# First recurrence stage of a decoder kernel, rebuilt as an unrolled pipeline over groups

## The edit

The token shift moves from DVE to PE: every weight is split into a part for h and a part for the token before (ACT scales both once, at the start), and a projection takes both parts, the second with h read one token earlier from a tile that has a zero column in front. A projection so has twice the matmuls. The tail of a group (norm of the recurrence's output, gate, output projection, add to x) runs within the next group's program instead of its own, with statistics of its own and two tiles for r. The loops of this stage become straight code. The sum of the eight factors moves from POOL to PE, after the first group of the second sublayer, with ACT taking it out of PSUM. The nine loads of the second layer count on one semaphore, and each of its users waits for all nine. The recurrence's vector program is cut into five functions, used again in the eighth sublayer in the old order, with one more wait. The diff, cut to its core:

```diff
+        rwkv_hT = LATE[:, GB * D:GB * D + SHIFTED_N].rearrange("p (c j t) -> p c j t", c=KC, j=GB)
+        rwkv_w_last = bits[:, :].bitcast(F32)[:, 0:3 * KC * D]
...
+        rwkv_r = [wkv_r, LATE[:, 3 * GB * D:4 * GB * D].rearrange("p (c j t) -> p c j t", c=KC, j=GB)]
+        rwkv_ln = wkv_pp
...
-            dve.tensor_scalar(mix_less1, cols[:, a:b], -1.0, None, ALU.add).then_inc(o.sem, o.one())
+            dve.tensor_scalar(mix_rest, cols[:, a:b], -1.0, 1.0, ALU.mult, ALU.add).then_inc(S["rwkv_mix_ready"], 1)
+            dve.memset(rwkv_hT[:, :, :, 0:1].rearrange("p c j t -> p (c j) t"), 0.0).then_inc(S["rwkv_mix_ready"], 1)
             dve.wait_ge(S["first_x_loaded"], 16)
-            two = lambda t: t.rearrange("p c j t -> p c (j t)")
-
-            def shifted(g):
-
-                dve.wait_ge(S["hT_ready"], hT_count(0, g))
-                h8 = hT[:].rearrange("p c j t -> p (c j) t")
-                d8 = rwkv_diff.rearrange("p c j t -> p (c j) t")
-                dve.tensor_tensor(d8[:, :, 1:T], h8[:, :, 1:T], h8[:, :, 0:T - 1], ALU.subtract).then_inc(o.sem, o.one())
-                dve.tensor_copy(d8[:, :, 0:1], h8[:, :, 0:1]).then_inc(o.sem, o.one())
-                dve.wait_ge(o.sem, o.now())
-
-            def mixed(n):
-
-                for c in range(KC):
-                    ins = dve.scalar_tensor_tensor(flat(rwkv_mix["kvr"[n]][:, c]), flat(rwkv_diff[:, c]),
-                                                   mix_less1[:, KC * n + c:KC * n + c + 1], flat(hT[:, c]),
-                                                   ALU.mult, ALU.add)
-                ins.then_inc(S["rwkv_mixed"], 1)
+
+            def x_of(g):
+                return lambda j: x[:, g * GB + j, :]
+
+            def wkv_out(j):
+                return bank2(2 + j // 2)[:, j % 2, :]

             def added(g):
                 for pair in range(2):
                     dve.wait_ge(S["rwkv_out"], g * 2 + (pair + 1))
                     add_to_x(dve, g, pair, bank2(6 + pair)).then_inc(S["x_done"], 2)

-            def group(g, first=False, last=False):
-
-                xg = lambda j: x[:, (g + 1) * GB + j, :]
-
-                def next_stats():
-                    if not first:
-                        added(g - 1)
-                    if not last:
-                        norm_stats_vector(dve, o, xg)
-
-                def next_norm():
-                    if last:
-                        summary_context_vector(dve, o)
-                    else:
-                        norm_apply_vector(dve, 0, g + 1, xg, lambda j: h[:, j, :], "h_ready")
-
+            def out_stats_of(g):
+
+                dve.wait_ge(S["wkv_psum"], g + 1)
+                for j in range(GB):
+                    dve.bn_stats(out_stats[:, j, :], wkv_out(j)).then_inc(o.sem, o.one())
+                dve.wait_ge(o.sem, o.now())
+                carry_wait(dve)
+                for j in range(GB):
+                    ins = dve.bn_aggr(out_mv[:, j, :], out_stats[:, j, :])
+                ins.then_inc(S["rwkv_out_stats"], 1)
+
+            def out_normed(g):
+
+                dve.wait_ge(S["rwkv_out_rstd"], g + 1)
+                for j in range(GB):
+                    ins = dve.tensor_scalar(rwkv_normed[:, j, :], wkv_out(j), out_mv[:, j, 0:1], out_rstd[:, j:j + 1],
+                                            ALU.subtract, ALU.mult)
+                ins.then_inc(S["rwkv_n"], 1)
+
+            def gate_halved(g):
+
+                r = flat(rwkv_r[g % 2])
+                dve.wait_ge(S["rwkv_kvr"], g * 3 + 3)
+                dve.tensor_scalar(r, r, 0.5, 0.5, ALU.mult, ALU.add).then_inc(o.sem, o.one())
+
+            def gated(g):
+
+                r = flat(rwkv_r[g % 2])
+                dve.wait_ge(o.sem, o.now())
+                dve.wait_ge(S["rwkv_ln"], g * 2 + 2)
+                dve.tensor_tensor(r, r, flat(rwkv_ln), ALU.mult).then_inc(S["rwkv_gated"], 1)
+
+            norm_vector(dve, o, 0, 0, x_of(0), lambda j: h[:, j, :], "h_ready")
+            dve.wait_ge(S["x_loaded"], 16)
+            for g in range(G):
+                last = g == G - 1
                 dve.wait_ge(S["rwkv_kvr"], g * 3 + 1)
-                wkv_vector(dve, o, g, two(wkv_k), two(wkv_v), "first0", False, v_ready=g * 3 + 2, next_stats=next_stats,
-                           next_norm=next_norm)
+                wkv_peaks_vector(dve, o, wkv_two(wkv_k))
+                if g >= 2:
+                    added(g - 2)
+                wkv_args_vector(dve, o, wkv_two(wkv_k), "first0", False)
+                if not last:
+                    dve.wait_ge(S["hT_psum"], (turned(0) * G + g) * KC + KC)
+                    norm_stats_vector(dve, o, x_of(g + 1))
+                if g:
+                    out_stats_of(g - 1)
+                if not last:
+                    norm_apply_vector(dve, 0, g + 1, x_of(g + 1), lambda j: h[:, j, :], "h_ready")
+                wkv_den_vector(dve, o, g)
+                if g:
+                    out_normed(g - 1)
+                wkv_sums_vector(dve, o, wkv_two(wkv_v), v_ready=g * 3 + 2)
+                if g:
+                    gate_halved(g - 1)
+                if last:
+                    summary_context_vector(dve, o)
+                wkv_numerator_vector(dve, o, g)
+                if g:
+                    gated(g - 1)
                 if last:
                     summary_state_vector(dve, o)
-                else:
-                    shifted(g + 1)
-                    mixed(0)
-
-                dve.wait_ge(S["wkv_psum"], g + 1)
-                wkv_out = lambda j: bank2(2 + j // 2)[:, j % 2, :]
-                norm_stats_vector(dve, o, wkv_out)
-                if last:
-                    summary_vector(dve, o)
-                else:
-                    mixed(1)
-                norm_apply_vector(dve, 0, g, wkv_out, lambda j: rwkv_normed[:, j, :], "rwkv_n", 1)
-
-                dve.wait_ge(S["rwkv_kvr"], g * 3 + 3)
-                dve.tensor_scalar(flat(wkv_r), flat(wkv_r), 0.5, 0.5, ALU.mult, ALU.add).then_inc(o.sem, o.one())
-                if not last:
-                    mixed(2)
-                dve.wait_ge(o.sem, o.now())
-                dve.wait_ge(S["rwkv_ln"], g * 2 + 2)
-                dve.tensor_tensor(flat(wkv_r), flat(wkv_r), flat(wkv_e2), ALU.mult).then_inc(S["rwkv_gated"], 1)
-
-            layernorm_vector(dve, o, 0, 0)
-            shifted(0)
-            for n in range(3):
-                mixed(n)
-            dve.wait_ge(S["x_loaded"], 16)
-            group(0, first=True)
-            with dve.Fori(1, G - 1) as g:
-                o.loop(g - 1, 22)
-                group(g)
-            o.end(G - 2)
-            group(G - 1, last=True)
+                wkv_divide_vector(dve, o, g)
+            added(G - 2)
+            gate_halved(G - 1)
+            out_stats_of(G - 1)
+            summary_vector(dve, o)
+            out_normed(G - 1)
+            gated(G - 1)
             added(G - 1)

...
+            def turned_in(g):
+
+                for c in range(KC):
+                    act.wait_ge(S["hT_psum"], (turned(0) * G + g) * KC + (c + 1))
+                    act.copy(rwkv_hT[:, c, :, 1:T + 1], ps[:, c, :].rearrange("p (j t) -> p j t", j=GB))\
+                        .then_inc(S["hT_ready"], 1)
+
+            def mix_weights():
+
+                act.wait_ge(S["rwkv_mix_ready"], 2)
+                act.wait_ge(S["w0_loaded"], 16)
+                for n, name in enumerate("kvr"):
+                    now, last = part(W_A, W0, name), rwkv_w_last[:, n * KC * D:(n + 1) * KC * D]
+                    for c in range(KC):
+                        act.activation(last[:, c * D:(c + 1) * D], now[:, c, :], ACT.Copy,
+                                       scale=mix_rest[:, KC * n + c:KC * n + c + 1])
+                        ins = act.activation(now[:, c, :], now[:, c, :], ACT.Copy,
+                                             scale=cols[:, COLS["tm_k"][0] + KC * n + c:COLS["tm_k"][0] + KC * n + c + 1])
+                    ins.then_inc(S["rwkv_mix_ready"], 1)
+
+            def keys_copied(g):
+                act.wait_ge(S["rwkv_kvr_psum"], g * 3 + 1)
+                act.copy(wkv_two(wkv_k), ps[:, 4:6, :]).then_inc(S["rwkv_kvr"], 1)
+
+            def values_copied(g):
+                act.wait_ge(S["rwkv_kvr_psum"], g * 3 + 2)
+                if g:
+                    act.wait_ge(S["wkv_v_used"], g)
+                act.copy(wkv_two(wkv_v), ps[:, 4:6, :]).then_inc(S["rwkv_kvr"], 1)
+
+            def gate_tanh(g):
                 act.wait_ge(S["rwkv_kvr_psum"], g * 3 + 3)
-                act.activation(wkv_r.rearrange("p c j t -> p c (j t)"), ps[:, 6:8, :], ACT.Tanh, scale=0.5)\
-                    .then_inc(S["rwkv_kvr"], 1)
-                if not last:
-                    turn_scalar(act, 0, g + 1)
-                    projected(g + 1, 0)
-                for c in range(KC):
-                    act.wait_ge(S["rwkv_n_psum"], g * 2 + (c + 1))
```

(246 more changed lines are left out.)

39 lines of the change are left out of this document (14 added, 25 removed).

## The program it belongs to

```python
h = layernorm(x)
last = shift(h, 1)                      # the token before, 0 for the first
k = (h * tm_k + last * (1 - tm_k)) @ Wk.T     # v and r likewise
w = -exp(time_decay); u = time_first
for t in range(128):
    qt = maximum(pp, k[t] + u)
    out[t] = (exp(pp - qt) * aa + exp(k[t] + u - qt) * v[t]) / (exp(pp - qt) * bb + exp(k[t] + u - qt))
    new = maximum(pp + w, k[t])
    aa, bb, pp = exp(pp - new) * aa + exp(k[t] - new) * v[t], exp(pp - new) * bb + exp(k[t] - new), new
x += (sigmoid(r) * (layernorm(out) * ln_g + ln_b)) @ Wo.T
```

## The kernel as it stood

| what | before |
|---|---|
| time, median of 3 | 2278.0 us |
| the profiled execution's own time | 2279.33 us |
| its span in the trace | 2277.5 us |
| PE busy | 1746.3 us (77%) |
| DVE busy | 1470.7 us (65%) |
| ACT busy | 879.4 us (39%) |
| POOL busy | 612.3 us (27%) |
| mean granted clock of TensorE | 0.854 of full speed |

### One profiled run, no edit

One profiled execution on the slowest core, in us unless ns is written; L12 is line 12 of the kernel. 1 busy time (PEld: TensorE's weight loads), 2 busy tenths in 40 slices (PEclk: granted clock), 3 DMA queues, 4 the chain that ended last, 5 costly groups with the idle time before them and its releaser, 6 DMA issues.

```text
span 2277.5 us, 32900 instructions
## 1 busy us (share of the span) xinstructions
PE 1746.3 (77%) x10998; PEld 1293.5 (57%) x11002; DVE 1470.7 (65%) x2673; ACT 879.4 (39%) x1905; POOL 612.3 (27%) x599
## 2 busy tenths in 40 slices
PE   3673688799986999999999978941269997854554
PEld 2352466467653788887888845731148885643222
DVE  6997568599977555554655567988752233335785
ACT  2330027388863233332333305953124443332343
POOL 0133222233314355443455412311150000011110
PEclk8775799899987899999999989975569998976675
DMA  6000000100000433442433200000010001000000
GB/s 252 0 0 0 5 0 1 45 2 0 0 29 5 114 106 105 112 113 81 113 105 105 58 0 3 1 24 0 1 74 0 0 0 56 0 19 0 0 0 37
DMA packets 25524, 89.09 MB, mean 39 GB/s; under 512 B 5301, under 2 KB 5815, under 8 KB 23415
## 3 DMA queue, kind: packets, MB, share of 16 engines
q1 hardware_dynamic: 25462, 88.31, 12.9%
HBM read 85.16 MB, written 2.62 MB: 39 GB/s over the span
## 4 chain that ended last, share of the span: by engine, by line
PE 62%; DVE 18%; issue 10%; ACT 5%; POOL 3%; DMA 0%; DVEq 0%; POOLq 0%; ACTq 0%; SPq 0%
PE ps L1831 16%; PE ps L1844 8%; PE ps L323 5%; PE ps L1014 5%; PE ps L2131 4%; PE ps L2150 4%; PE ps L1045 3%; PE ps L1023 3%; ACT WORK L1187 2%; PE ps L674 2%; DVE h L253 2%; PE ps L1064 2%; PE ps L2588 2%; PE ps L307 1%; PE ps L1421 1%
## 5 line engine op out<-in xcount | busy, mean ns | idle before, releaser
L1831 PE MATMUL ps<-hT_all,moe_cut 128*128 x1536 | 382.0, 398 | 0.0
L1831 PEld LDWEIGHTS ps<-hT_all,moe_cut 128*128 128x128 f32 x1536 | 282.1, 190 | 62.0 <-issue 3.0
L281 POOL TENSOR_TENSOR veps<-mv,epsilons 128x4 f32<-128x4 f32 x60 | 24.5, 408 | 900.8 <-DVE mv L246 885.4
L1187 ACT ACTIVATE WORK<-WORK 128x64 f32<-128x64 f32 (+1 forms) x896 | 250.3, 361 | 18.1 <-DVE WORK L1102 18.0
L1868 POOL TENSOR_TENSOR moe_cut<-bits,ones 128x512 fp32r<-128x512 f32 (+1 forms) x128 | 138.3, 1081 | 287.1 <-PE ps L1844 197.9
L1844 PEld LDWEIGHTS ps<-moe_cut,moe_in_cut 128*128 128x128 f32 x1536 | 199.7, 188 | 14.0 <-DVE moe_in_cut L1725 2.9
L1844 PE MATMUL ps<-moe_cut,moe_in_cut 128*128 128x256 f32 x1536 | 202.7, 281 | 2.5 <-DVE moe_in_cut L1725 2.5
L1725 DVE TENSOR_TENSOR moe_in_cut<-WORK,moe_in_cut 128x512 fp32r<-128x512 f32 x128 | 143.5, 1121 | 87.9 <-ACT moe_in_cut L1763 87.9
L307 PE MATMUL ps<-const,h 128*128 128x128 f32 x288 | 56.3, 360 | 163.6 <-DVE h L253 131.3
L1014 PE MATMUL ps<-WORK 128*128 128x512 f32 x320 | 169.3, 615 | 11.5 <-POOL WORK L1233 8.9
L1718 DVE TENSOR_TENSOR WORK<-WORK 128x512 f32<-128x512 f32 x128 | 88.6, 692 | 129.5 <-ACT WORK L1761 129.5
(11 more groups left out here) (353 smaller groups left out, 3716.4 us busy)
## 6 DMA issues: line engine op xcount, KB each, us to landing
WORK<-moe_wT SPq DMA_DIRECT2D x128, 256.0 KB, 3.9
bits<-moe_weights SPq DMA_DIRECT2D x64, 384.0 KB, 4.2
WORK<-w_in SPq DMA_DIRECT2D x4, 1024.0 KB, 7.5
LATE<-w3f SPq DMA_DIRECT2D x1, 3072.0 KB, 10.5
ctx<-ctx_in SPq DMA_DIRECT2D x1, 2048.0 KB, 17.8
LATE<-f SPq DMA_DIRECT2D x1, 2048.0 KB, 22.9
ctxT<-ctxT_in SPq DMA_DIRECT2D x1, 2048.0 KB, 30.6
out<-x SPq DMA_DIRECT2D x1, 2048.0 KB, 6.3
```

What stands on the lines that cost most here:

```text
L1187: ins = act.activation(row_of, row_of, ACT.Exp, bias=att_max[:, k % 4, a:a + 1])
L1831: ins = pe.matmul(ps[:, bank, :], cut[:, a, first:first + P], hT_parts[b][:, c, bass.ds(at, N)], start=(c == 0 and (a, b) == (0, 1)), stop ...
```

## A guess before measuring

DVE was taken to bound the first stage; with shorter turns, a later first scan and a longer tail it would end near 175 instead of 187 us, 12 us less, giving 2266 us, between 2255 and 2277 us.

## Measured

The kernel now needs 0.56% less time.

The kernel takes 2265.56 us (median of 4 runs, 2264.15 to 2266.35) against 2277.85 us before in the same comparison: 12.3 us less, ratio 0.9944 with a 95% interval of 0.993 to 0.9958. The forecast was 2266 us, between 2255 and 2277 us.

The account below looks back on a forecast made before the run.

Parts of the forecast that it names:

- Mixing off VectorE: First stage: shift and mixing leave DVE, 18.7 and 4.8 us, about 23 us, about 6 us of it before the first scan.
- The price on TensorE: First stage: PE takes over twice the matmuls, which cost 61.1 us before and would cost another 40 to 60 us.
- The strongest danger named: First stage: PE stays at low clock, doubled projections take 13 us, turns pass 42 us, kernel 2290 us; slower's chance 0.08.
- Straight code: First stage: writing out the loop should close some small gaps between dependent instructions, an estimate of 5 us.
- Turns of about 34 us and a tail of 16 us: First stage: turns about 34 us instead of 37 to 43, and about 16 us of un-overlapped tail after the last group.
- VectorE's gate did wait for TensorE: First stage, each turn: the gate should wait for PE by a few us, behind k's projection and the normed output's transposes.
- The first scan: First stage's start: first scan about 3 us later than 30.12 us, from k's doubled projection and scaling the weights first.
- The later stages should hardly move: After the first stage: almost no change, since the shared semaphore waits for loads landed long before.

## Looking back

### Why the prediction was right, and where it was wrong

**Main cause.** The stage became 16.05 us shorter, and the kernel 12.3 us faster. About 12 of the 16 us came because the token shift on TensorE and the later tail were made together, and about 4 because the sum of the eight factors left GpSimd. The first stage ended at 187.07 us before. With the shift alone moved to TensorE it ended at 192.02 us and the kernel was slower (2283.94 against 2278.2 us). With the later tail, the straight code and the factor sum on TensorE, but the shift left on VectorE, in the better of two orders, it ended at 182.18 us and the kernel took 2276.75 us, the same as before within the interval. With all but the factor sum it ended at 175.03 us and the kernel took 2268.95 us. With all of it the stage ends at 171.02 us. So the shift cost 4.95 us of the stage where it came alone, and brought 11.16 us where the later tail was there already.

Alone, the shift takes about 5 us of work from VectorE in a turn (35.05 to 29.90 us busy in the second) and gives them back as waits: a group's tail then stands behind the doubled projection of the next k, and the turn takes 38.15 us instead of 37.57. Alone, the later tail removes those waits but leaves VectorE 33.69 us of work in that turn, and TensorE idle for 5.80 us before k, because k needs the mixing. Together VectorE has 28.50 us of work, TensorE 29.33 us, and they overlap in a turn of 30.77 us. Whether yet another order of the later tail alone would do better was not tried.

**Mixing off VectorE: right.** The prediction took about 23 us of VectorE's work away, of which about 6 us lay ahead of the first scan. Between the first scan and the stage's end VectorE was busy for 139.4 us before (33.88 + 35.05 + 38.74 + 31.68) and 117.6 us after (23.25 + 28.50 + 29.79 + 36.10): 21.7 us less, 5.9 of it from the factor sum, since with that sum put back on GpSimd it was 123.5 us. The 15.8 us left compare with about 17 forecast.

**The price on TensorE: right, at its low end.** Forecast were 40 to 60 us more for the doubled projections; it became 41.9 us (61.1 to 103.0). The strongest danger named, TensorE staying at the low clock and a kernel of 2290 us, did not come: the granted clock was 1.00 in the first two turns and 0.95 in the third, after 0.67, 0.77 and 0.79 before. With the same later tail but single projections it read 0.70 and 0.73 in the two middle turns. So the denser work on TensorE brought the matmuls to the upper level (2.4 GHz), and doubling them cost 1.69 times their time. The Trainium skill, page "TensorE: Matmul & The Clock Gate", section "What's actually happening", says it in one sentence: "the default state is throttled, and activity releases the throttle." This case's traces agree in these places: with TensorE idle from 200 to 237 us, in the second sublayer of the kernel before, the granted clock reads 0.50, and it reads 1.00 through the dense turns. They do not agree everywhere: in the third sublayer of the kernel after, the clock reads 0.50 from 237.69 to 243.69 us while TensorE is busy throughout.

**Straight code: wrong.** The prediction gave it 5 us, for small gaps between dependent instructions in the loop, and had no row for them. Written out alone, it changed nothing (2278.69 against 2278.2 us, the turn 37.54 against 37.57 us). In that turn VectorE had been busy for 35.05 us, so there were 2.5 us of idle time, and waits for GpSimd's root (0.90 us) and for ScalarE's normed output (1.27 us) were most of it. The pieces called issue in a chain, some 6 us in this turn, can look like such gaps, but they are steps that the chain could not attribute; before one is priced, the engine's busy time in the same window has to be looked at.

**Turns of about 34 us and a tail of 16 us: the sizes were off.** The forecast was a stage end near 175 us: 33 us to the first scan, three turns of 34, a tail of 16, which leaves 24 us for the last group's recurrence. Measured were 31.3 us, turns of 25.1, 30.8 and 33.0 (88.9 together), a tail of 18.8 (152.18 to 171.02 us), and 32.0 us for the last group's recurrence. The misses are -1.7, -13.1, +2.8 and +8.0 us, -4.0 in all, so the stage's end was near by luck in part. The step that was wrong in the turns: the later tail takes a tail out of the first turn and puts one more into the last stretch, while the forecast gave every turn the same length. In the last stretch the summary's 64 small matmuls (11.66 us) also stood on the chain. VectorE's gate did wait for TensorE, but less than the few us assumed (1.81 us in the second turn, 1.42 in the third). The first scan came 1.1 us later instead of 3: the first doubled projection took 9.40 us instead of 6.45, but began at 20.73 instead of 22.53 us, with no mixing ahead of it.

**A term that was left out: the factor sum.** The prediction's sum had no row for it. Put back on GpSimd alone, it lengthened the stage by 4.0 us (175.03 instead of 171.02 us), with VectorE's instructions beside it stretched (41.98 instead of 36.10 us busy in the last stretch). That is as much as the stage ended earlier than forecast, but the misses above that nearly cancel make this agreement luck too.

**"The later stages should hardly move": wrong by 3.1 us.** The third sublayer went from 36.5 to 39.6 us with the same instructions. The two misses, 4.0 us more gained in the stage than forecast and 3.1 us lost here unforeseen, cancelled almost wholly, and so it is luck that the forecast of 2266 us came so near to 2265.56 us. Here are TensorE's matmuls in the third sublayer (start us, us, line, count), the second group before:

```profile
252.06 1.99 PE L674 MATMUL ps<-LATE,hT 128*128 128x256 f32 x8
...
255.04 2.00 PE L674 MATMUL ps<-LATE,hT 128*128 128x256 f32 x8
```

and after:

```profile
235.89 2.78 PE L741 MATMUL ps<-LATE,hT 128*128 128x256 f32 x8
...
240.60 3.55 PE L741 MATMUL ps<-LATE,hT 128*128 128x256 f32 x8
```

In windows of 2 us in these places (start:end, length, busy time of PE, PEld, DVE, ACT, POOL, granted clock, DMA share, GB/s), before:

```profile
253.69:255.69 2.00, 2.00 (x7) 0.89 (x6) 1.93 (x5) 0.00 (x0) 0.03 (x1) 1.00 0.00 0
```

and after:

```profile
239.69:241.69 2.00, 2.00 (x5) 0.91 (x4) 0.00 (x0) 0.00 (x0) 0.00 (x0) 0.50 0.00 0
```

The same eight records take 1.99 us at the upper clock level and 3.55 us at the lower. Both kernels start this sublayer at 0.50 and read 1.00 within 10 us; the one before then dips once, for about 4 us, in its third group, the one after falls back in its second group and again in its third. What decides when it falls is open. It is not the factor sum's matmuls (39.6 us with that sum on GpSimd too), nor the length of TensorE's idle time ahead of the sublayer (28.5 and 40.9 us in two kernels with 39.6 us, 37.7 and 41.0 us in two with 36.4 to 36.5 us). All four kernels with the later tail showed 39.6 us and all three without it (the kernel before, straight code alone, shift alone) 36.4 to 36.5 us, one trace of each. In each of the four, the stage's change plus these 3.1 us comes within 1 us of the change in the median time, so the loss is hardly an accident of single traces. But these four also share the other parts of the change, such as the one semaphore for the loads, so that the tail is the reason is not shown.

### What to carry to other kernels

Moving work off the engine that sets the time paid here only when no chain of waits through the other engine closed within the same turn. Where such a chain exists, try moving the dependent tail into the next turn at the same time, and test each half alone, since here one half was slower and the other gave nothing that could be measured. When a tail moves, add up the first and the last turn separately: here the first lost one and the last stretch gained one. Price matmuls that are added to a half-idle TensorE by rows at both clock levels, because they may raise the clock of those already there. When a total agrees with the forecast, compare it stage by stage: here misses of 4 and 3 us hid in it.

### What the runs showed of the hardware

GpSimd's sum lengthened several of VectorE's instructions by nearly the same step rather than in proportion: 1.08 us on a scan of 2.28 us, 1.03 us on a tensor_scalar of 0.66 us and 1.07 us on a multiplication of 1.22 us, beside GpSimd additions of 1.92 us each (13.41 us for 7). Another multiplication there grew by 0.61 us only, and instructions that read PSUM did not grow. The Trainium skill, page "SBUF — State Buffer", section "SBUF: two separate sides", says of the ports that these two engines share: "The shared pair is an exclusive lock, not a bandwidth split". Steps that don't grow with the instruction's length fit that better than a shared rate, which would have stretched the long ones more; no run here shows the lock itself.

The first doubled projection took 9.40 us for its 16 records where later ones took 7.13 us: its first three pairs of records took 2.05, 1.92 and 1.54 us and the later pairs 1.02. The granted clock reads 1.00 throughout, as it does from the start of the span, with TensorE idle too, so the profile does not show that the clock was the reason.
